# Weights table in every eighth partition with zeros between, and a gather over 128 partitions: a one-core kernel on Trainium2

## The chip, the core and the metric

The kernel runs on one core of a Trainium2 chip. The metric is device time in microseconds. The kernel before took 100.32 us (median of 3 runs, 100.08 to 100.53). A profiled execution gives the span from the first to the last record and the whole device time of that same execution.

## What is computed

Two residual layers are applied to x, of shape 32 x 32 x 512 (32 samples, 32 rows each, 512 features), all in float32; the mask is int32:

```python
# layer 0: W is 512 x 512, mask is 32 x 512 x 512 of 0 and 1, coeff has 32 entries
output = einsum('bsi,oi->bso', x, W) + b
sign = 2 * mask - 1
x = x + output + einsum('bsi,bio->bso', x, sign) * coeff[:, None, None]
# layer 1: weights is 16 x 32 x 32, condition has 32 entries of 0 to 15
Wc = weights[condition]
x = x + einsum('bct,bcd->bdt', x, Wc)
```

The mask is 32 x 1 MB and is by far the largest input.

## The kernel before

The kernel is one block with hand-written instruction lists for each engine, tied by semaphores. Samples go in 8 groups of 4.

SyncE issues nearly all transfers in one order: W (L143), the first half of x (L144), then mask after mask into `raw`, a ring of 8 slots of 1 MB (`load_mask`, L137), with the second half of x after the third mask (L148). From the ninth mask on, each issue waits until VectorE has converted the mask that had the slot (`signs`, L136). The last two masks come in six pieces (L151). Behind them in the same queue stand the stores of the groups (L141, L156, L158).

ScalarE issues four small transfers at the start (L182 to L185): the conditions, the coefficients, the bias, and the table of layer 1, `cw`, 64 KB. `cw` is laid over two slots of `x1` that are first written by sample 4. After these four, ScalarE copies transposed W and x out of PSUM (L188, L192), the bias (L197), and each sample's layer-0 result into `x1` (`evacuate`, L205).

VectorE sets `ones` (L235), folds the identity into `ident_c` (L237), prepares the row of conditions (L241 to L247), copies halves of W and x (L252, L265), builds `onehot` from the condition row that TensorE broadcast to all partitions in `mix[0]` (L257; `kq` holds the partition's number), converts each mask to plus or minus the coefficient (`convert`, L277, into `sgn`), turns the gathered weights (`turn_weights`, L290) and finishes each group (L295). GpSimd makes the identity (L164, L166) and `kq` (L168), and later adds the identity to the gathered weights (L174).

TensorE transposes W and x (L342 to L360), starts sample 0, broadcasts the bias (L418), then does the gather: two calls (four matmul passes in the trace) at L428 that select, for each sample, the 32 x 32 matrix of its condition. The stationary operand is `onehot` (16 partitions x 128 columns), the moving one is `cw`, read with a step of 32 elements between neighbouring columns, 512 columns a pass. Then samples follow: `linear` (L381) with W, `signed` (L386) with the converted mask, into four bands of 32 output rows each, and per group the second layer (L401). Sample 1 follows directly on the gather. The column sums (L451) come once, ahead of the second layer of group 0.

Of the kernel before, what the change touches and what calls it, by code (L numbers as in the profile page):

```python
# [7 lines left out]
ALU = mybir.AluOpType  # L8
# [3 lines left out]
P = 128  # L12


def cond_resid_kernel(
# [17 lines left out]
    B, S, D = x.shape  # L33
    NCOND, C, _ = weights.shape
    T = D // P
# [2 lines left out]
    SLOTS = 2 * BG  # L38
    LAST = G - 1
    HALF = D // 2  # L40

    PIECES = [(2, 0, 2 * D), (2, 2 * D, 4 * D),
              (3, 0, 2 * D), (3, 2 * D, 3 * D), (3, 3 * D, 3 * D + HALF), (3, 3 * D + HALF, 4 * D)]
    assert S == C == 32 and T == BG == 4 and G % 2 == 0 and B * S == 2 * T * P and 2 * NCOND == C
# [5 lines left out]
    cw_v = weights.rearrange("n c d -> n (c d)")  # L50

    with ExitStack() as ctx:
        def sb(name, shape, dt=F32):
            return ctx.enter_context(nc.sbuf_tensor(name, shape, dt))

        def pb(name, shape):
            return ctx.enter_context(nc.psum_tensor(name, shape, F32))

        def sem(name):
            return ctx.enter_context(nc.semaphore(name))  # L60
# [6 lines left out]
        x1 = sb("x1", [P, SLOTS, D])  # L67

        w_in = x1[:, 0:T, :]
        cw = x1[0:NCOND, T:T + C * C // D, :].rearrange("n a e -> n (a e)")  # L70
        y = sb("y", [P, G, D])
        wT = sb("wT", [P, T * D])
        w2 = sb("w2", [P, B, C])
# [3 lines left out]
        kq = sb("kq", [P, 1])  # L77
# [5 lines left out]
        bias_all = sb("bias_all", [P, D])  # L83
        twice_c = sb("twice_c", [P, B])
        minus_c = sb("minus_c", [P, B])
        onehot = sb("onehot", [NCOND, T, B])

        acc = [pb(f"acc{n}", [P, D]) for n in range(BG)]
        mix = [pb(f"mix{n}", [P, D]) for n in range(2)]
# [5 lines left out]
        w_landed = sem("w_landed")  # L95
        x_landed = [sem(f"x_landed{n}") for n in range(2)]
        small_landed = sem("small_landed")
        cw_landed = sem("cw_landed")
        ident_zero = sem("ident_zero")
        ident_ready = sem("ident_ready")  # L100
# [8 lines left out]
        onehot_ready = sem("onehot_ready")  # L109
# [22 lines left out]
        @block.sync  # L132
        def _(sp):
            def load_mask(b):
                if b >= SLOTS:
                    sp.wait_ge(signs, b - SLOTS + 1)  # L136
                sp.dma_start(raw[:, b % SLOTS, :], mask_v[b, :, :]).then_inc(mask_landed[b % SLOTS], 16)  # L137

            def store(g):
                sp.wait_ge(y_ready, g + 1)  # L140
                sp.dma_start(out_v[g, :, :], y[:, g, :]).then_inc(stored, 16)  # L141

            sp.dma_start(w_in, w_v).then_inc(w_landed, 16)  # L143
            sp.dma_start(x_in[:, 0, :], x_v[0, :, :]).then_inc(x_landed[0], 16)  # L144
            for b in range(B - 2):
                load_mask(b)
                if b == 2:
                    sp.dma_start(x_in[:, 1, :], x_v[1, :, :]).then_inc(x_landed[1], 16)  # L148
            for n, (j, lo, hi) in enumerate(PIECES):
                sp.wait_ge(signs, B - SLOTS - BG + j + 1)  # L150
                sp.dma_start(raw[:, BG + j, lo:hi], mask_v[BG * LAST + j, :, lo:hi]).then_inc(piece_landed[n], 16)  # L151

            for g in range(LAST):
                store(g)
            sp.wait_ge(y_ready, LAST + 1)
            sp.dma_start(out_v[LAST, 0:P - S, :], y[0:P - S, LAST, :]).then_inc(last_stored, 16)  # L156
            sp.wait_ge(y_ready, LAST + 2)
            sp.dma_start(out_v[LAST, P - S:P, 0:HALF], y[P - S:P, LAST, 0:HALF]).then_inc(last_stored, 16)  # L158
            sp.wait_ge(last_stored, 48)
            sp.wait_ge(stored, 16 * LAST)  # L160
# [19 lines left out]
        @block.scalar  # L180
        def _(act):
            act.dma_start(cond_row[:, :], cond.unsqueeze(0)).then_inc(small_landed, 16)  # L182
            act.dma_start(row[:, B:2 * B], coeff.unsqueeze(0)).then_inc(small_landed, 16)
            act.dma_start(bias_row[:, :], bias.unsqueeze(0)).then_inc(small_landed, 16)
            act.dma_start(cw, cw_v).then_inc(cw_landed, 16)  # L185
            for t in range(0, T, 2):
                act.wait_ge(wT_done, t + 1)
                nc.scalar.activation(wT[:, D * t:D * t + D], acc[t][:, :], ACT.Copy).then_inc(wT_act, 1)  # L188

            def copy_x(n, t):  # L190
                act.wait_ge(xtr_done, T * n + t + 1)
                nc.scalar.activation(xT[:, t, D * n:D * n + D], xtr[n][t][:, :], ACT.Copy).then_inc(xT_act, 1)  # L192

            copy_x(0, 0)
            copy_x(0, 2)
            act.wait_ge(bias_done, 1)
            nc.scalar.activation(bias_all[:, :], mix[0][:, :], ACT.Copy).then_inc(bias_ready, 1)  # L197

            def evacuate(b):
                g, j = b // BG, b % BG  # L200
                act.wait_ge(acc_done, b + 1)
                if j == 0 and g >= 2:

                    act.wait_ge(mix_done, g - 1)
                nc.scalar.activation(x1[:, b % SLOTS, :], acc[j][:, :], ACT.Copy).then_inc(x1_ready, 1)  # L205

            def convert_piece(n, lo, hi):
                j = PIECES[n][0]
                b = BG * LAST + j
                act.wait_ge(piece_landed[n], 16)  # L210
                act.wait_ge(acc_done, b - SLOTS + 1)
                nc.scalar.activation(sgn[:, BG + j, lo:hi], raw[:, BG + j, lo:hi], ACT.Identity,  # L212
                                     bias=minus_c[:, b:b + 1], scale=twice_c[:, b:b + 1]).then_inc(signs_act, 1)

            for b in range(3):
                evacuate(b)
            copy_x(1, 0)
            copy_x(1, 2)
            for b in range(3, B - 3):
                evacuate(b)  # L220
            convert_piece(0, 0, 2 * D)
            evacuate(B - 3)
            convert_piece(2, 0, D)
            convert_piece(4, 3 * D, 3 * D + HALF)
            evacuate(B - 2)
            act.wait_ge(acc_done, B)
            nc.scalar.activation(x1[:, SLOTS - 1, 0:HALF], acc[3][:, 0:HALF], ACT.Copy).then_inc(x1_ready, 1)
            act.wait_ge(acc_done, B + 1)
            nc.scalar.activation(x1[:, SLOTS - 1, HALF:D], gat[0][:, 0:HALF], ACT.Copy).then_inc(x1_ready, 1)
            act.wait_ge(y_ready, LAST + 3)  # L230
            act.dma_start(out_v[LAST, P - S:P, HALF:D], y[P - S:P, LAST, HALF:D]).then_inc(last_stored, 16)

        @block.vector
        def _(dve):
            nc.vector.memset(ones[:, :], 1.0).then_inc(ones_ready, 1)  # L235
            dve.wait_ge(ident_ready, 1)
            nc.vector.tensor_reduce(ident_c[:, :], ident[:, :].rearrange("p (k c) -> p c k", c=C),  # L237
                                    AX_X, ALU.add).then_inc(table_step, 1)
# [11 lines left out]
            def copy_w(t):  # L250
# [3 lines left out]
            copy_w(1)  # L254
            dve.wait_ge(bc_done, 1)
            dve.wait_ge(kq_ready, 1)
            nc.vector.tensor_scalar(onehot[:, :, :], mix[0][0:NCOND, 0:B].unsqueeze(1).to_broadcast([NCOND, T, B]),  # L257
                                    kq[0:NCOND, 0:1], None, ALU.is_equal).then_inc(onehot_ready, 1)
            nc.vector.tensor_scalar(twice_c[:, :], mix[0][:, B:2 * B], 2.0, None, ALU.mult).then_inc(coeff_ready, 1)
            nc.vector.tensor_scalar(minus_c[:, :], mix[0][:, B:2 * B], -1.0, None, ALU.mult).then_inc(coeff_ready, 1)  # L260
            copy_w(3)
# [252 lines left out]
```

## Time and profile before

| | |
|---|---|
| median of 3 runs | 100.32 us (100.08 to 100.53) |
| the profiled execution, whole | 100.22 us |
| its span | 98.4 us |
| TensorE matmul busy | 85.7 us (87%) |
| VectorE busy | 55.3 us (56%) |
| ScalarE busy | 27.2 us (28%) |
| GpSimd busy | 4.0 us (4%) |
| bytes moved | 38.96 MB, mean 396 GB/s |
| mean granted TensorE clock | 0.965 of full |

Busy is time with an instruction in flight; register, branch, semaphore and DMA-issuing instructions don't count. Ends of matmuls are modelled. A strip of 40 digits divides the span into slices of 2.46 us, each digit the busy share in tenths (9 is 90% or more). PEclk is the clock that TensorE was granted: 1.00 is its level of 2.4 GHz, 0.50 that of 1.2 GHz. The DMA share is the mean busy share of the core's 16 DMA engines; packets are cut to stretches roughly, so a short stretch can read a little over 1.

### The profile page before, as it was taken

The numbers are of one execution on the slowest core, as the hardware profiler recorded it, in microseconds if no ns is written. First come the engines' busy times: TensorE is split into PE (matmuls) and PEld (weight loads), VectorE is DVE, ScalarE is ACT, GpSimd is POOL, SyncE is SP. The second block draws the span as 40 slices with busy tenths as digits, with TensorE's granted clock in tenths as the row PEclk, the third lists the DMA queues.
The fourth block names the chain that finished last, engine by engine and source line by source line (L and its number), as shares of the span: only waits on it lengthen the run. The fifth ranks groups of instructions, "written<-read, shape, count | busy, mean of one in ns | idle before, by whom it ended". The sixth has DMA issues, their size and how long they took to land.

```text
span 98.4 us, 1603 instructions
## 1 busy us (share of the span) xinstructions
PE 85.7 (87%) x678; PEld 33.1 (34%) x678; DVE 55.3 (56%) x61; ACT 27.2 (28%) x44; POOL 4.0 (4%) x8
## 2 busy tenths in 40 slices
PE   0069996999999999999999999999977987799960
PEld 0068993221228225532233223323211221123410
DVE  2022228915605991299996755575558555853860
ACT  1402222220026234022242242234222222227720
POOL 3000000000660000000000000000000000000000
PEclk9999999985579999999999999999999999999999
DMA  2999999999999999999999999999999999999974
GB/s 40 390 377 400 416 426 426 420 420 423 426 413 420 423 426 420 416 423 416 423 420 420 420 416 420 423 426 426 410 416 420 426 423 420 400 416 383 399 286 126
DMA packets 6876, 38.96 MB, mean 396 GB/s; under 512 B 805, under 2 KB 1125, under 8 KB 2646
## 3 DMA queue, kind: packets, MB, share of 16 engines
q1 hardware_dynamic: 6784, 38.77, 96.5%
q8 instruction: 5, 0.08, 0.3%
q10 hardware_dynamic: 86, 0.10, 0.3%
q14 instruction: 1, 0.01, 0.0%
HBM read 36.77 MB, written 2.10 MB: 395 GB/s over the span
## 4 chain that ended last, share of the span: by engine, by line
PE 44%; DMA 40%; DVE 11%; issue 2%; DVEq 1%
DMA raw<-in_mask_Bx4096x_ik_dram 35%; PE acc L386 11%; PE acc L381 10%; DVE sgn L277 9%; DMA x<-in_L_cond_W_dram 5%; PE gat L428 4%; PE acc L345 3%; PE mix L401 3%; PE acc L342 2%; PE mix L360 2%; PE gat L451 2%; PE acc L360 2%; PE acc L343 2%; DVE y L295 2%; PE mix L418 1%
## 5 line engine op out<-in xcount | busy, mean ns | idle before, releaser
L277 DVE TENSOR_SCALAR sgn<-raw,twice_c,minus_c 128x2048 f32<-128x2048 int32 x30 | 39.4, 1342 | 14.2 <-DMA raw<-in_mask_Bx4096x_ik_dram 10.7
L386 PE MATMUL acc<-sgn,xT 128*32 128x512 f32 (+1 forms) x256 | 34.3, 603 | 2.8 <-DVE sgn L277 2.7
L381 PE MATMUL acc<-wT,xT 128*32 128x512 f32 (+1 forms) x256 | 34.4, 614 | 0.9 <-DVE xT L265 0.9
L205 ACT ACTIVATE x<-acc 128x512 f32<-128x512 f32 x31 | 18.5, 598 | 49.8 <-PE acc L386 49.8
L386 PEld LDWEIGHTS acc<-sgn,xT 128*32 128x32 f32 x256 | 7.8, 112 | 25.2 <-issue 12.6
L381 PEld LDWEIGHTS acc<-wT,xT 128*32 128x32 f32 x256 | 8.2, 113 | 20.7 <-issue 20.6
L401 PE MATMUL mix<-x,w2r 128*32 128x512 f32 x62 | 8.4, 594 | 0.0
L342 PE MATMUL acc<-ident,x 128*128 128x128 f32 x8 | 2.8, 447 | 5.8 <-DMA x<-in_L_cond_W_dram 5.8
L295 DVE SCALAR_TENSOR_TENSOR y<-bias_all,w2r,mix 128x512 f32<-128x512 f32 (+1 forms) x8 | 5.9, 742 | 1.9 <-PE mix L401 1.9
L252 DVE COPY wT<-acc 128x512 f32<-128x512 f32 x2 | 1.4, 692 | 5.5 <-PE acc L345 2.8
L342 PEld LDWEIGHTS acc<-ident,x 128*128 128x128 f32 x8 | 2.2, 328 | 5.8 <-issue 5.8
L174 POOL TENSOR_TENSOR w2r<-w,ident_c 128x1024 f32<-128x1024 f32 x1 | 3.2, 3192 | 23.8 <-DVE w L290 23.8
L290 DVE STREAM_TRANSPOSE w<-gat 128x512 f32<-128x512 f32 x2 | 1.9, 1028 | 3.1 <-PE gat L428 3.1
L428 PE MATMUL gat<-x,onehot 16*128 16x512 f32 x4 | 3.7, 1049 | 0.0
L345 PE MATMUL acc<-ident,x 128*128 128x128 f32 x12 | 3.4, 423 | 0.0
L285 DVE TENSOR_SCALAR sgn<-raw,twice_c,minus_c 128x512 f32<-128x512 int32 (+2 forms) x4 | 2.3, 580 | 1.9 <-PE acc L386 1.2
L188 ACT ACTIVATE wT<-acc 128x512 f32<-128x512 f32 x2 | 1.2, 598 | 7.5 <-PE acc L345 7.5
L401 PEld LDWEIGHTS mix<-x,w2r 128*32 128x32 f32 x62 | 1.9, 110 | 3.6 <-issue 3.6
L212 ACT ACTIVATE sgn<-raw,minus_c,twice_c 128x1024 f32<-128x1024 int32 (+2 forms) x3 | 2.7, 885 | 1.5 <-DMA raw<-in_mask_Bx4096x_ik_dram 1.5
L265 DVE COPY xT<-gat 128x512 f32<-128x512 f32 x1 | 0.7, 692 | 4.2 <-PE gat L360 4.2
L345 PEld LDWEIGHTS acc<-ident,x 128*128 128x128 f32 x12 | 2.5, 223 | 0.1
L343 PE MATMUL acc<-ident 128*128 128x128 f32 x8 | 2.5, 417 | 0.0
(46 smaller groups left out, 34.5 us busy)
## 6 DMA issues: line engine op xcount, KB each, us to landing
raw<-in_mask_Bx4096x_ik_dram SPq DMA_DIRECT2D x30, 1024.0 KB, 17.4
sgn<-in_x_dram SPq DMA_DIRECT2D x2, 1024.0 KB, 11.4
out_dram<-y SPq DMA_DIRECT2D x7, 256.0 KB, 9.0
raw<-in_mask_Bx4096x_ik_dram SPq DMA_DIRECT2D x3, 512.0 KB, 17.4
x<-in_L_cond_W_dram SPq DMA_DIRECT2D x1, 1024.0 KB, 4.9
raw<-in_mask_Bx4096x_ik_dram SPq DMA_DIRECT2D x1, 256.0 KB, 17.6
raw<-in_mask_Bx4096x_ik_dram SPq DMA_DIRECT2D x2, 128.0 KB, 17.4
out_dram<-y SPq DMA_DIRECT2D x1, 192.0 KB, 2.1
```

The source lines that it names most:

```text
L174: nc.gpsimd.tensor_tensor(w2r[:, :, 0:BG * C].rearrange("p g (b d) -> p g b d", b=BG), w2[:, :, :].rearrange("p (g b) d -> p g b d", b=BG) ...
L205: nc.scalar.activation(x1[:, b % SLOTS, :], acc[j][:, :], ACT.Copy).then_inc(x1_ready, 1)
L277: nc.vector.tensor_scalar(sgn[:, b % SLOTS, :], raw[:, b % SLOTS, :], twice_c[:, b:b + 1], minus_c[:, b:b + 1], ALU.mult, ALU.add).then_in ...
L295: nc.vector.scalar_tensor_tensor(y[p0:p1, g, lo:hi], bias_all[p0:p1, lo:hi], w2r[p0:p1, g, BG * C:BG * C + 1], bank, ALU.mult, ALU.add).th ...
L342: nc.tensor.matmul(to, block_w, ident[:, :], start=True, stop=False)
L343: last = nc.tensor.matmul(to, ident[:, :], ident[:, :], start=False, stop=True)
L345: last = nc.tensor.transpose(to, block_w, ident[:, :])
L360: last = nc.tensor.transpose(xtr[n][t][:, :].rearrange("p (i r) -> p r i", r=T)[:, r, :], x_in[:, n, D * r:D * r + D].rearrange("p (a t) - ...
L381: nc.tensor.matmul(bank[S * t:S * t + S, 0:w], x_of(g, j, t), wT[:, D * t + lo:D * t + lo + w], start=True, stop=False)
L386: return nc.tensor.matmul(bank[S * t:S * t + S, 0:w], x_of(g, j, t), sgn[:, slot, D * t + lo:D * t + lo + w], start=False, stop=True)
L401: return nc.tensor.matmul(bank[S * j:S * j + S, 0:w], w2r[:, g, C * j:C * j + C], x1[:, (BG * g + j) % SLOTS, lo:lo + w], start=True, stop ...
L428: last = nc.tensor.matmul(gat[n][:, :], onehot[:, :, :].rearrange("n t b -> n (t b)"), cw.rearrange("n (c d) -> n d c", c=C)[:, n * NCOND: ...
```

## The change

The table's tile `cw` now takes all 128 partitions of the same two `x1` slots. VectorE sets it to zero right after `ones`; ScalarE's load of the table waits for that and writes its 16 rows to partitions 0, 8, 16 and so on. `onehot` takes 128 partitions, and its comparison is made with the condition times 8, so that partition 8n stands for condition n. The two gather calls, whose text is the same, so contract over 128 partitions, of which the 112 between the rows hold zeros in both operands (no condition times 8 equals their number).

```diff
+    GAP = P // NCOND
...
-        cw = x1[0:NCOND, T:T + C * C // D, :].rearrange("n a e -> n (a e)")
+        cw = x1[:, T:T + C * C // D, :].rearrange("n a e -> n (a e)")
...
-        onehot = sb("onehot", [NCOND, T, B])
+        onehot = sb("onehot", [P, T, B])
...
-            act.dma_start(cw, cw_v).then_inc(cw_landed, 16)
+            act.wait_ge(cw_zero, 1)
+            act.dma_start(cw[0:P:GAP, :], cw_v).then_inc(cw_landed, 16)
...
             nc.vector.memset(ones[:, :], 1.0).then_inc(ones_ready, 1)
+            nc.vector.memset(cw, 0.0).then_inc(cw_zero, 1)
...
-            nc.vector.tensor_scalar(onehot[:, :, :], mix[0][0:NCOND, 0:B].unsqueeze(1).to_broadcast([NCOND, T, B]),
-                                    kq[0:NCOND, 0:1], None, ALU.is_equal).then_inc(onehot_ready, 1)
+            nc.vector.tensor_scalar(onehot[:, :, :], mix[0][:, 0:B].unsqueeze(1).to_broadcast([P, T, B]),
+                                    float(GAP), kq[:, 0:1], ALU.mult, ALU.is_equal).then_inc(onehot_ready, 1)
```

## Rows read from the trace of the kernel before

**Rows 1.** The page: the span in 40 slices of 2.46 us.
```profile
PE   0069996999999999999999999999977987799960
PEclk9999999985579999999999999999999999999999
DMA  2999999999999999999999999999999999999974
```
**Rows 2.** Stretches: engines' busy us, PEclk, DMA share, GB/s at each line's end.
```profile
0.00:3.00 3.00, 0.00 (x0) 0.00 (x0) 0.53 (x2) 0.80 (x1) 0.79 (x7) 1.00 0.31 85
3.00:19.60 16.60, 12.95 (x65) 9.93 (x65) 6.98 (x13) 3.47 (x6) 0.00 (x0) 1.00 1.01 412
...
21.40:28.30 6.90, 6.90 (x31) 1.49 (x33) 3.04 (x3) 0.60 (x1) 2.96 (x1) 0.51 1.02 419
28.30:49.00 20.70, 20.70 (x192) 8.65 (x188) 14.14 (x14) 5.98 (x10) 0.23 (x1) 1.00 1.01 421
49.00:84.00 35.00, 32.83 (x300) 9.10 (x296) 22.43 (x20) 10.18 (x17) 0.00 (x0) 1.00 1.01 420
```
**Rows 3.** Mask loads (L137) issued in 42 to 50 us, issue to landing.
```profile
L137 SPq DMA_DIRECT2D raw<-in_mask_Bx4096x_ik_dram x5: 328/328/477, 43.5 to 49.2; - x5
DMA to landing us min/median/max: 11.5/14.0/15.8
```
**Rows 4.** Chain that ended last: start, us, what (pieces from 40.27 us on).
```profile
40.27 1.04 PE mix L401 x8
...
42.10 3.55 DVE sgn L277 x3
...
49.16 15.79 DMA raw<-in_mask_Bx4096x_ik_dram
...
66.35 18.46 DMA raw<-in_mask_Bx4096x_ik_dram
```
**Rows 5.** Timeline of the last microseconds: start, us, engine, line, what.
```profile
89.91 0.81 DVE L285 TENSOR_SCALAR sgn<-raw,twice_c,minus_c 128x1024 f32<-128x1024 int32 x1 [1.20 <-PE acc L386]
...
92.19 0.60 ACT L212 ACTIVATE sgn<-raw,minus_c,twice_c 128x256 f32<-128x256 int32 x1 [0.17 <-DMA raw<-in_mask_Bx4096x_ik_dram]
```
**Rows 6.** Timeline of the first microseconds, the lines ahead of and behind the additions.
```profile
0.82 0.17 DVE L235 MEMSET ones<- 32x128 f32 x1 [0.82 <-PEq L504]
1.50 0.37 DVE L237 TENSOR_REDUCE ident_c<-ident 128x32 f32<-128x128 f32 x1 [0.52 <-POOL ident L166]
1.84 0.34 ACTq L185 DMA_DIRECT2D x<-in_L_cond_weights_dram  x1
2.20 1.28 ACT L188 ACT_TABLE_LOAD   x1 [2.20 <-issue]
5.82 0.17 DVE L241 TENSOR_SCALAR wrap<-cond_row 1x32 f32<-1x32 int32 x1 [3.96 <-DMA bias_row<-in_L_cond_b_dram]
7.69 0.60 ACT L188 ACTIVATE wT<-acc 128x512 f32<-128x512 f32 x1 [4.21 <-PE acc L345]
9.82 0.34 DVE L257 TENSOR_SCALAR onehot<-mix,kq 16x128 f32<-16x128 f32 x1
```
**Rows 7.** DMA: ScalarE's queue (packets, MB, share); the table's load (KB, us to landing).
```profile
q10 hardware_dynamic: 86, 0.10, 0.3%
...
x<-in_L_cond_weights_dram ACTq DMA_DIRECT2D x1, 64.0 KB, 6.3
```
**Rows 8.** VectorE's groups of width 128x512 and 128x2048 (page, part 5; mean ns).
```profile
L277 DVE TENSOR_SCALAR sgn<-raw,twice_c,minus_c 128x2048 f32<-128x2048 int32 x30 | 39.4, 1342 | 14.2 <-DMA raw<-in_mask_Bx4096x_ik_dram 10.7
...
L252 DVE COPY wT<-acc 128x512 f32<-128x512 f32 x2 | 1.4, 692 | 5.5 <-PE acc L345 2.8
```
**Rows 9.** TensorE in the chain around the gather: start, us, line and passes.
```profile
17.57 1.05 PE mix L418 x2
18.62 1.00 PE acc L386 x8
19.62 3.61 PE gat L428 x4
23.23 1.86 PE acc L381 x8
25.09 1.71 PE acc L386 x8
26.80 1.61 PE acc L381 x8
28.41 0.86 PE acc L386 x8
```
**Rows 10.** Stretches of TensorE alone: busy us and passes, PEclk, DMA share, GB/s.
```profile
6.80:15.50 8.70, 8.70 (x44) 1.00 1.02 415
16.50:19.50 3.00, 2.99 (x18) 1.00 1.03 429
19.50:21.40 1.90, 1.90 (x7) 0.99 0.99 414
21.40:23.20 1.80, 1.80 (x7) 0.50 1.00 414
23.20:28.30 5.10, 5.10 (x29) 0.51 1.02 421
28.30:29.20 0.90, 0.90 (x12) 1.00 0.99 419
```

More of the change, by code:

```diff
@@ L97, in cond_resid_kernel @@
         small_landed = sem("small_landed")
+        cw_zero = sem("cw_zero")
         cw_landed = sem("cw_landed")
```

## The prediction, made before the changed kernel was run

> **What bounds the kernel now.** I read the strip of 40 slices first. TensorE looks full, but so does the DMA row, in every slice from the third to the last but two [rows 1]. Two full resources can't both be the bound, so the next view is the table by stretches. TensorE has 20.7 of 20.7 us busy in 28.3 to 49 us and only 32.8 of 35.0 afterwards, so it is behind in the first stretch and has caught up by the second; the DMA engines stand at a share of 1.01 and 420 GB/s in both, and also in the stretch in which TensorE's clock is at half [rows 2]. The rate of the transfers doesn't change with the state of the compute engines. The bound is the transfer of about 37 MB that must come in.
>
> TensorE and VectorE can hurt this only by handing back a ring slot so late that the SyncE queue runs empty. How near that comes is read from the time from issue to landing of the mask loads: the longer it is, the more stands ahead. The thinnest place of the steady part is the load issued at 43.5 us, in the group of five with a minimum of 11.5 us [rows 3]. Its own 1.05 MB take 1.05/0.421 = 2.5 us at the rate of [rows 2], so some 9.0 us of other loads stood ahead of it. That is my reserve: compute work ahead of 43.5 us may come 9 us later, or any amount earlier, before the DMA engines notice.
>
> The chain that ended last says the same in its second half: it goes from TensorE and VectorE at 40 to 49 us into one mask transfer of 15.8 us and another of 18.5 us [rows 4]. A reader could take its first half as proof that work ahead of 40 us is critical. It isn't: a transfer that lands 15.8 us after its issue, where 2.5 us would do, was waiting in a queue for the rest. The end is the last piece of mask, converted from 92.19 us with 0.17 us of waiting for its transfer [rows 5], and 98.4 - 92.2 = 6.2 us of work on it and stores. Neither of these holds anything of the change.
>
> **The change part by part.** It touches work at 1 to 2 us, at 9.8 us and from 19.6 us on.
>
> The memset on VectorE. Its kind and width, 128 x 1024, isn't in the trace. Ones of 32 x 128 took 0.17 us [rows 6], which scaled by 8 is 1.36 us and my upper bound; the lower is 0.69 us, the price of a 128x512 copy out of PSUM [rows 8]. The nearest in width is the 128 x 1024 conversion at 0.81 us [rows 5]; I take 0.8, which agrees with half of the 1.34 us of a 128x2048 conversion plus a fixed part [rows 8]. VectorE's `ones` ends at 0.99 us, so the memset ends at 1.8 us (at the latest 2.35). Behind it on VectorE stands the fold of the identity, 0.37 us, now at 1.50 us and then at 1.8 to 2.35; then VectorE waits for the small rows until 5.82 us [rows 6]. So 3.1 us or more of that 3.96 us wait remain: path cost nothing, with the wait as its cover; without cover it would be 0.8 us of compute against the 9 us reserve.
>
> A page prices this memset alone: the Trainium skill, "VectorE: DVE Perf Modes", section "Zero memsets can be issued as uint32", says that a memset takes one cycle per element. Estimated from that page, 1024 elements would take 1.07 us, and the sum would be the same; no run here shows it yet.
>
> ScalarE's new wait. The table's load is issued at 1.84 us now [rows 6]. The wait lets it go at 1.8 to 2.35 us plus the hand-over, so it moves by 0 to 0.6 us. Queued behind it on ScalarE is only the 1.28 us load of the activation table, and the first copy comes at 7.69 us after an idle 4.21 us [rows 6]: nothing. The three small loads that VectorE needs stand ahead of the wait. The table landed 6.3 us after issue, at 8.1 us [rows 7]; the gather wants it at 19.6 us [rows 9], a cover of 11.4 us. The bytes are the same, 64 KB in 16 rows; ScalarE's whole queue used 0.3% of the DMA engines, 0.3 us of span in 86 packets [rows 7]. Where the rows land may alter this a little; I bound it at 0.1 us less (a third of that queue) and at 0.3 us more (all of it a second time), and take 0.
>
> `onehot` goes from 16 to 128 partitions at 128 elements each, and one more arithmetic step in the same instruction. The 16-partition form took 0.34 us [rows 6]. Bounds: 0 and another 0.34 us, hidden as TensorE wants it 9 us later; I take 0. The two coefficient rows behind it, which the first conversions need at 16.3 us, have the same cover.
>
> The gather. Four passes take 3.61 us, 0.90 each, where samples' passes run 8 in 0.86 to 1.0 us [rows 9]. At unchanged stream length I hold the passes at 0.9 us each. The bounds are half of that (a plain pass of the bias broadcast took 1.05/2 = 0.53 us [rows 9], so a gain of about 1.5 us) and twice (3.6 us more). Both stay far inside the 9 us reserve.
>
> What may change is the clock. TensorE was busy without a gap from 16.5 us, at the full level, 2.4 GHz; at 21.4 us, during the gather, the granted clock fell to 0.50, 1.2 GHz, and it came back at about 28.3 us, when samples had run for 5 us [rows 10]. What came before the fall is the 1-row bias broadcast and the 16-row gather; 8.7 us of transposes with 128 rows at a like pace never lost it [rows 10]. So few rows are the suspect, and 128 may cure it. Price: the 32 passes from 23.23 us took 1.86 + 1.71 + 1.61 + 0.86 = 6.04 us, and at the full level four blocks of 0.86 are 3.44 [rows 9]. The cure is worth 2.6 us of TensorE at 29 us. The gather's own passes took the same 0.9 us on either side of the fall, so I give them none of it. Where do the 2.6 us go? Samples 3 to 7 and the ring slots come up to 2.6 us earlier, mask loads are issued up to 2.6 us earlier and stand 2.6 us longer in a queue that never was empty. The next limit is the DMA, at once.
>
> A rule speaks against that cure. The Trainium skill, "TensorE: Matmul & The Clock Gate", section "Why this matters for your kernels", ties clock drops in mid-kernel to idle gaps between bursts of matmuls. By that rule rows of zeros would do nothing, and the sum by either is the same. This trace disagrees with it as the whole story: in 19.5 to 21.4 us 1.90 of 1.90 us were busy, and then the clock fell [rows 10].
>
> Sum: 98.4 of span + 0 (memset) + 0 (wait, load) + 0 (onehot) + 0 (gather and clock, absorbed) + 1.82 outside of the span = 100.22 us, the profiled execution's time. The median of before stands 0.1 above it; I forecast on the median: 100.3 us.
>
> **The rivals.** (a) The clock is held and the gain reaches the end: 100.3 - 2.6 = 97.7 us. For it: the chain that ended last runs through TensorE up to 41 us [rows 4]. Against: the 9 us of queued loads [rows 3] and the constant 420 GB/s [rows 2]; a load issued earlier can't land earlier. Chance 0.04, and 0.02 more for a smaller gain.
>
> (b) The edit doesn't do what it says to the clock: the fall comes anyway, since the 1-row broadcast or the wide-stepped read causes it. For it: that broadcast stands 2 us ahead of the gather. Then nothing on TensorE moves, 100.3 us. This splits the forecast (clock held 0.6, not held 0.27) but not the time.
>
> (c) Slower: the scattered table load costs more on the one resource that is full. Place: ScalarE's queue at 2 to 9 us, between W, x and the first masks. Price: 0.3 us x 16 engines / 86 packets = 56 ns of one engine per packet [rows 7]; were each 4 KB row cut into 16 pieces instead of one, 240 more packets would cost 240 x 0.056 / 16 = 0.84 us, 101.1 us. It decides from 0.5 us, that is some 143 more packets. Against: each row stays 4 KB in one stretch on both sides. Chance 0.05.
>
> (d) The gather or the table comes so late that the ring drains: it needs more than 9 us beyond now (the table after 28.6 us instead of at 8.1), and each further microsecond costs one. Twice the gather's length gives 0 by this reckoning. Chance 0.02.
>
> **How the numbers follow.** The forecast, DMA-bound with either clock, has 0.87, (a) 0.06, (c) 0.05, (d) 0.02. Within 0.5% (about what a measurement of this kernel can tell from no change) is 99.8 to 100.8 us. Three runs of before spread over 0.45 us; the load's price gives -0.1 to +0.3. The range is 99.8 to 100.8: it holds the forecast's own cases and leaves out 0.13. Faster by over 0.5% 0.06, within 0.87, slower 0.07.
>
> **What would show each step.** Memset 0.7 to 1.36 us, and VectorE still waiting for the small rows at 5.8 us. Table landed before 10 us. The gather near 3.6 us for four passes. The granted clock at 1.00 through 21 to 28 us if few rows were the cause, and then sample 3 some 2.6 us earlier. Mask loads with issue-to-landing minima of 11.5 to 14 us, DMA share still 1.0 from 3 to 92 us, the last piece at 92.2 us, a tail of 6.2 us. The forecast is wrong if the DMA share of before hides idle time that an earlier issue can fill, which would show as an earlier last piece, or if the table's queue takes over 0.8% of the DMA engines.

## The result and the profile after

The changed kernel took 99.74 us (median of 14 runs, 99.52 to 99.98), beside 100.09 us for the kernel before on the same chips (14 runs). The ratio is 0.9958, with a 95% interval of 0.9945 to 0.9971: 0.42% or 0.42 us faster (the two medians by themselves are 0.35 us apart, well inside that interval). That is less than the 0.5% of the forecast's "same", but it is clear of zero, and the time lies 0.06 us under the range. The forecast was no change at all, so 0.4 us have to be found.

The page of the changed kernel, strips and totals; they answer to [rows 1]:

```profile
span 98.0 us, 1604 instructions
...
PE   0069969999999999999998798779877987799960
...
PEclk9999999999999999999999999999999999999999
DMA  1999999999999999999999999999999999999974
```

The fall of the clock is gone, and TensorE shows small gaps from about 51 us on, where before they began at about 71. The DMA row is as full as before. The stretches show where time went. First the changed kernel (us, engines' busy times, PEclk, DMA share, GB/s), to be held against [rows 2]:

```profile
3.00:19.60 16.60, 12.87 (x67) 8.62 (x68) 7.50 (x13) 4.54 (x7) 0.00 (x0) 1.00 1.01 421
...
21.40:28.30 6.90, 6.90 (x60) 3.27 (x64) 4.97 (x6) 2.39 (x4) 3.21 (x1) 1.00 1.02 420
28.30:49.00 20.70, 20.70 (x196) 7.47 (x192) 14.01 (x13) 5.98 (x10) 0.00 (x0) 1.00 1.01 420
49.00:84.00 35.00, 29.88 (x264) 7.40 (x260) 21.46 (x18) 8.39 (x14) 0.00 (x0) 1.00 1.01 421
```

Three of the four rates are as they were, within 1 GB/s. In 3.0 to 19.6 us 412 GB/s became 421. At that rate the missing 9 GB/s over 16.6 us are 9 x 16.6 / 421 = 0.35 us. Taken microsecond by microsecond, the kernel before:

```profile
5.00:6.00 1.00, 0.22 (x1) 0.25 (x2) 0.17 (x1) 0.00 (x0) 0.00 (x0) 1.00 0.97 391
6.00:7.00 1.00, 1.00 (x5) 1.00 (x6) 0.35 (x2) 0.00 (x0) 0.00 (x0) 1.00 1.00 315
7.00:8.00 1.00, 1.00 (x7) 1.00 (x6) 0.00 (x0) 0.31 (x1) 0.00 (x0) 1.00 1.02 360
```

and the changed one:

```profile
5.00:6.00 1.00, 0.14 (x1) 0.17 (x1) 0.00 (x0) 0.00 (x0) 0.00 (x0) 1.00 0.92 371
6.00:7.00 1.00, 1.00 (x5) 1.00 (x6) 0.45 (x3) 0.00 (x0) 0.00 (x0) 1.00 1.07 451
7.00:8.00 1.00, 1.00 (x7) 1.00 (x5) 0.07 (x1) 0.23 (x1) 0.00 (x0) 1.00 0.97 402
```

Before, the DMA engines were fully busy at 6 to 8 us and moved 315 and 360 GB/s: busy, but slow. (A stretch of one microsecond reads up to some 40 GB/s off by the cut alone, as those from 8 to 20 us do in all these traces; these two lie beyond that.) Over the three microseconds it was 1.07 MB against 1.22 MB, and the 0.16 MB between are 0.38 us at 420 GB/s. This is when the table's load lands (6.3 us after 1.84 before, 5.8 us after 2.09 now).

The trace also keeps the length of every packet, that is of every single piece that a DMA engine moves, and these show whose time it was. The table's own 16 packets of 4 KB took 0.16 us each in both kernels. The 8 KB packets of SyncE's queue take 0.31 us each almost everywhere. Before, those that started between 6 and 8 us took 0.39 us on average and up to 0.60; in the changed kernel they took 0.31. All of them from 4 to 15 us together had, beyond 0.313 us a packet and shared over 16 engines, 0.42 us before and 0.07 us after. So the load was not slow itself; the x and the masks beside it were.

The last piece of mask, 92.19 us before [rows 5], comes 0.35 us earlier, and the work behind it is of the same length:

```profile
91.84 0.60 ACT L216 ACTIVATE sgn<-raw,minus_c,twice_c 128x256 f32<-128x256 int32 x1 [0.21 <-DMA raw<-in_mask_Bx4096x_ik_dram]
```

The edits themselves, in the changed kernel's timeline (to be held against [rows 6]):

```profile
1.14 0.91 DVE L240 MEMSET x<- 128x1024 f32 x1 [0.16 <-issue]
...
2.09 0.56 ACTq L189 DMA_DIRECT2D x<-in_L_cond_weights_dram  x1
2.67 1.28 ACT L192 ACT_TABLE_LOAD   x1 [2.67 <-DVE x L240]
...
9.88 0.34 DVE L262 TENSOR_SCALAR onehot<-mix,kq 128x128 f32<-128x128 f32 x1
```

And TensorE with the first transfers in the chain that ended last, against [rows 4] and [rows 9]:

```profile
17.77 3.62 PE gat L433 x4
21.39 1.00 PE acc L386 x8
22.38 0.86 PE acc L391 x8
...
24.96 0.68 PE mix L365 x4
...
29.09 15.62 DMA raw<-in_mask_Bx4096x_ik_dram
```

The gather's four passes took 3.62 us (3.61 before), and the four blocks behind it took 1.00 and three times 0.86, where before they took 6.04 in all. The transposes of x that follow, at 24.96 us here, started before at

```profile
29.27 0.68 PE mix L360 x4
```

that is 4.31 us later. Of these, 1.85 were there ahead of the gather (19.62 against 17.77): the transposes of W and x went faster in this trace. That isn't the change's doing, since over the traces of this case the gather starts anywhere from 17.5 to 19.6 us, also in kernels with equal TensorE code up to it. The held clock is the other 2.46 us. The chain leaves TensorE for the mask transfers at 29 us and no longer at 49. None of the 4.31 us is to be found at the end, which moved by the 0.35 of the transfers.

### The profile page after: what moved, and what is told of

It is laid out like the page before. It is cut to its first block, busy times and chain, and to the rows that moved or that the text cites. A ratio compares the mean times of both kernels' runs of the same rounds, so it can differ in the third digit from the quotient of the medians.

```text
span 98.0 us, 1604 instructions
## 1 busy us (share of the span) xinstructions
PE 82.3 (84%) x678; PEld 30.2 (31%) x678; DVE 56.7 (58%) x62; ACT 27.3 (28%) x44; POOL 4.0 (4%) x8
## 4 chain that ended last, share of the span: by engine, by line
DMA 59%; PE 29%; DVE 8%; issue 1%; DVEq 1%
DMA raw<-in_mask_Bx4096x_ik_dram 54%; PE acc L391 7%; DVE sgn L282 6%; PE acc L386 5%; DMA x<-in_L_cond_W_dram 5%; PE gat L433 4%; PE acc L350 2%; PE acc L347 2%; PE mix L365 2%; PE mix L406 2%; PE acc L365 1%; PE acc L348 1%; DVE y L300 1%; PE mix L423 1%; PE gat L365 1%
## 5 line engine op out<-in xcount | busy, mean ns | idle before, releaser
L391 PE MATMUL acc<-sgn,xT 128*32 128x512 f32 (+1 forms) x256 | 33.6, 590 | 5.7 <-DVE sgn L282 5.7
L386 PE MATMUL acc<-wT,xT 128*32 128x512 f32 (+1 forms) x256 | 32.8, 586 | 0.9 <-DVE xT L270 0.9
L209 ACT ACTIVATE x<-acc 128x512 f32<-128x512 f32 x31 | 18.5, 598 | 51.3 <-PE acc L391 51.2
L391 PEld LDWEIGHTS acc<-sgn,xT 128*32 128x32 f32 x256 | 7.1, 109 | 28.3 <-DVE sgn L282 19.4
L347 PE MATMUL acc<-ident,x 128*128 128x128 f32 x8 | 2.7, 429 | 5.9 <-DMA x<-in_L_cond_W_dram 5.9
L433 PE MATMUL gat<-x,onehot 128*128 128x512 f32 x4 | 3.7, 1054 | 0.0
L350 PE MATMUL acc<-ident,x 128*128 128x128 f32 x12 | 2.8, 360 | 0.0
L456 PEld LDWEIGHTS gat<-ones,w2r 32*128 32x128 f32 x16 | 1.9, 186 | 0.8 <-issue 0.8
## 6 DMA issues: line engine op xcount, KB each, us to landing
raw<-in_mask_Bx4096x_ik_dram SPq DMA_DIRECT2D x30, 1024.0 KB, 18.5
raw<-in_mask_Bx4096x_ik_dram SPq DMA_DIRECT2D x3, 512.0 KB, 17.4
raw<-in_mask_Bx4096x_ik_dram SPq DMA_DIRECT2D x2, 128.0 KB, 17.4
```

Source lines behind the costliest of these rows:

```text
L347: nc.tensor.matmul(to, block_w, ident[:, :], start=True, stop=False)
L350: last = nc.tensor.transpose(to, block_w, ident[:, :])
L386: nc.tensor.matmul(bank[S * t:S * t + S, 0:w], x_of(g, j, t), wT[:, D * t + lo:D * t + lo + w], start=True, stop=False)
L391: return nc.tensor.matmul(bank[S * t:S * t + S, 0:w], x_of(g, j, t), sgn[:, slot, D * t + lo:D * t + lo + w], start=False, stop=True)
L433: last = nc.tensor.matmul(gat[n][:, :], onehot[:, :, :].rearrange("n t b -> n (t b)"), cw.rearrange("n (c d) -> n d c", c=C)[:, n * NCOND: ...
```

## The experiments

Three explanations were open. **Placement**: 16 rows of 4 KB that go to 16 neighbouring partitions slow the other transfers that run beside them, and rows that stand apart do so less. **Clock or gather**: the 128 rows bring the gain through TensorE. **Issue time**: the load leaves 0.25 us later and misses a collision. All ratios are to the kernel before on the same chip. How the transfers fared is given as above, in slowed packets: the time that the 8 KB packets from 4 to 15 us took beyond 0.313 us each, over 16 engines (0.42 us before, 0.07 after).

**The changed kernel with the rows side by side.** Contraction over 128 partitions, memset and wait stay.

```diff
-    GAP = P // NCOND
+    GAP = 1
-            act.dma_start(cw[0:P:GAP, :], cw_v).then_inc(cw_landed, 16)
+            act.dma_start(cw[0:NCOND, :], cw_v).then_inc(cw_landed, 16)
```

> This is the changed kernel with the table's 16 rows in partitions 0 to 15 again; memset, wait and the contraction over 128 partitions stay. Placement theory (16 neighbouring rows slow the transfers beside them; the 8 KB packets of the big loads took long at 6 to 8 us before): the gain is gone, ratio to the kernel before 0.999 to 1.001, with 315 to 370 GB/s at 6 to 8 us. Gather or clock theory (the 128 rows bring the gain, by whatever way): ratio 0.996 as the changed kernel, granted clock 0.99 or more.

Measured: 100.14 us, ratio 1.001 (0.9999 to 1.002), granted clock 1.0. Its stretches:

```profile
6.00:7.00 1.00, 1.00 (x6) 1.00 (x6) 0.52 (x3) 0.00 (x0) 0.00 (x0) 1.00 1.18 389
7.00:8.00 1.00, 1.00 (x7) 1.00 (x6) 0.00 (x0) 0.42 (x1) 0.00 (x0) 1.00 0.85 291
```

The clock is held and the gain is gone; the dip is back (291 GB/s), and so are the slowed packets (0.39 us). That the clock was held is to be seen in the passes too: from the end of the gather to the next transposes, four blocks took 3.58 us, as in the changed kernel.

```profile
22.03 1.00 PE acc L386 x8
...
25.61 0.68 PE mix L365 x4
```

The 128 rows keep the clock up and are worth nothing in time. Placement alone was put back, so placement carries the gain: 1.001 against 0.9958, some 0.5 us.

**Every second partition, 32 rows.**

```diff
-    GAP = P // NCOND
+    GAP = 2
+    ROWS = GAP * NCOND
-        cw = x1[:, T:T + C * C // D, :].rearrange("n a e -> n (a e)")
+        cw = x1[0:ROWS, T:T + C * C // D, :].rearrange("n a e -> n (a e)")
```

> Table rows in every second partition of the first 32, contraction over 32 partitions. Placement theory: ratio 0.996, no dip at 6 to 8 us, as far as it is enough that no more than two of the rows stand in one group of four partitions. Clock theory: few rows again, so the granted clock falls in or behind the gather to a mean of 0.965 or so, and the ratio is 0.999 to 1.001.

Measured: 99.94 us, ratio 0.999 (0.998 to 1.0), granted clock 0.964. The clock part came as said: 32 rows don't hold it.

```profile
17.60:19.00 1.40, 1.40 (x6) 1.00 1.01 421
19.00:21.00 2.00, 2.00 (x3) 0.55 1.02 422
21.00:26.00 5.00, 5.00 (x25) 0.50 1.03 423
```

Those are TensorE's stretches, busy us and passes, PEclk, DMA share, GB/s: it falls within the gather again. The time missed the placement theory's value and lies at the edge of the clock theory's range: by its interval between nothing and half of the gain is there. But the rates at 6 to 8 us are 430 and 373 GB/s and the slowed packets 0.18 us, between the two kernels, so that this run doesn't speak for the clock; that a gain needs no held clock is shown by the run without a load below. Two rows in one group of four partitions may be less good than one, which the series of threes below takes up.

**The memset and the wait alone**, on the kernel before:

```diff
+            act.wait_ge(cw_zero, 1)
             act.dma_start(cw, cw_v).then_inc(cw_landed, 16)
...
+            nc.vector.memset(cw, 0.0).then_inc(cw_zero, 1)
```

> The kernel before with the memset of the table's 16 partitions and ScalarE's wait for it, and nothing else. Issue-time theory (the load goes out 0.25 us later and so misses W and the first masks at a bad moment): ratio 0.996, no dip. Placement theory: 0.999 to 1.001, dip moved by 0.2 us or so. Clock theory: 1.000, clock near 0.965.

Measured: 100.2 us, ratio 1.0015 (1.0003 to 1.0028), 365 and 279 GB/s at 6 to 8 us. Issue time falls: the later load digs the same hole (slowed packets 0.46 us). The wait itself gains nothing; by the interval it costs 0.03 to 0.28 us.

**No load of the table**, on the kernel before; the memset stands for it.

```diff
-            act.dma_start(cw, cw_v).then_inc(cw_landed, 16)
...
+            nc.vector.memset(cw, 0.0).then_inc(cw_landed, 16)
```

> The kernel before without the table's load; the gather runs on a zeroed table of 16 partitions, so layer 1 lacks its gathered matrices. Placement theory: the load's whole price is its 64 KB at 420 GB/s, 0.16 us, and the 0.35 us that it costs its neighbours: 0.5 us less, ratio 0.995. Clock theory: the 16-row gather is still there, so only the bytes are saved, 0.16 us, ratio 0.998.

Measured: 99.45 us, ratio 0.9942 (0.9925 to 0.9959), clock 0.965. The load's whole price in the kernel before is thus 0.58 us, where its 64 KB at 420 GB/s would be 0.16; with the 0.42 us of slowed packets these make the same. Spread over every eighth partition it costs 0.9958 - 0.9942, some 0.16 us: about its bytes, as near as the two intervals tell. It gained this at clock 0.965, so the clock isn't needed for it. (The expectations below go by medians instead: 0.65 us for the load before, 0.3 for the spread one.)

**The load at another time**, 16 neighbouring partitions, behind ScalarE's first copy of W:

```diff
-            act.dma_start(cw, cw_v).then_inc(cw_landed, 16)
             for t in range(0, T, 2):
                 act.wait_ge(wT_done, t + 1)
                 nc.scalar.activation(wT[:, D * t:D * t + D], acc[t][:, :], ACT.Copy).then_inc(wT_act, 1)
+                if t == 0:
+                    act.dma_start(cw, cw_v).then_inc(cw_landed, 16)
```

> The kernel before with the table's load issued behind ScalarE's first copy of W, at about 8.3 us instead of 1.8 us; 16 neighbouring partitions, no wait on a memset. Placement theory: the dip to 315 GB/s goes from 6 to 8 us to where the rows now land, 9 to 14 us, and the time stays, ratio 0.999 to 1.001. Rival (collision with W or the small loads at the start): no dip, ratio 0.996.

Measured: 100.1 us, ratio 0.9992 (0.9976 to 1.0008). Stretches (us, PEclk, DMA share, GB/s):

```profile
6.00:8.00 2.00, 1.00 1.02 430
10.00:11.00 1.00, 1.00 1.05 442
11.00:12.00 1.00, 1.00 1.08 307
12.00:13.00 1.00, 1.00 0.90 356
```

The hole at 6 to 8 us is filled and a like one stands at 11 to 13 us, where only masks and x are under way (slowed packets 0.31 us). The hole goes with this load and not with W or the start.

**The same late load to every eighth partition** (the changed kernel, with wait and load moved as above):

> The changed kernel with the wait and the table's load issued behind ScalarE's first copy of W, at about 8.3 us. Placement theory: where it goes decides, not when: ratio 0.995 to 0.997, no dip at 11 to 13 us where the late load to neighbouring rows had 307 GB/s. Rival (a load at this time costs the same wherever it goes, or the later time is free of cost by itself): 0.999 as the late load to neighbouring rows.

Measured: 99.75 us, ratio 0.9961 (0.9947 to 0.9974), clock 1.0:

```profile
10.00:11.00 1.00, 1.00 0.99 418
11.00:12.00 1.00, 1.00 1.05 446
12.00:13.00 1.00, 1.00 1.01 348
```

The time is as expected; "no dip" isn't quite, since one microsecond has 348 GB/s. Over the two it is 397 GB/s on average against 332, with slowed packets of 0.12 us against 0.31. The two late kernels differ in placement (and in memset and rows, which the first run priced at nothing): 0.9992 against 0.9961.

**Three more loads, placed in four ways.** To the changed kernel, three further loads of the same table into space that isn't used yet:

```diff
+            for to in (scrap[0:NCOND, 0, :], scrap[0:NCOND, 1, :], spare[0:NCOND, :]):
+                act.dma_start(to, cw_v).then_inc(scrap_landed, 16)
```

with `0:NCOND` (neighbours), `0:2 * NCOND:2`, `0:4 * NCOND:4` or `0:P:GAP` (every eighth).

> The changed kernel with three more loads of the same 64 KB table behind the first, into spare space, each to 16 neighbouring partitions. Placement theory: each costs what the table's load costs in the kernel before, 0.65 us by the run without a load (0.16 us of it bytes), so 1.9 us more than the changed kernel: 101.6 us, ratio 1.015, and a dip in the transfer rate several microseconds long. Rival (the dip is a matter of one collision with W's landing, not of where rows go): three times 0.16 us of bytes, 100.2 us, ratio 1.001.

> The same three loads, each to every eighth partition. Placement theory: each costs 0.16 us of bytes and at most 0.15 us of slowed neighbours (changed kernel against no load: 0.3 us), together 0.5 to 0.9 us: 100.2 to 100.6 us, ratio 1.001 to 1.006, about 1 us under the three with neighbouring rows. Rival (collision): the same time as the three with neighbouring rows.

> The changed kernel with three more loads of the 64 KB table, each to every second of the first 32 partitions. Neighbouring rows gave 1.0155, every eighth 1.0062. By the port table of the Trainium skill, page SBUF - State Buffer, every second of 32 and every eighth of 128 both reach 8 ports with two rows each. If that count alone decides: ratio 1.006. If rows within one group of four partitions hinder each other beyond it: between, 1.008 to 1.012.

> The same with each load to every fourth of the first 64 partitions: no two rows in one group of four, again 8 ports with two rows each by that table. Port count alone: 1.006. If the group of four decides: 1.006 too, with every second above it. If the reach over the upper 64 partitions decides: as every second, above 1.008.

| three more loads to | ratio to before | 95% interval | per load, over 0.9958 | slowed packets, in all |
|---|---|---|---|---|
| 16 neighbouring partitions | 1.0155 | 1.013 to 1.018 | 0.66 us | 1.37 us |
| every second of 32 | 1.0093 | 1.0074 to 1.0113 | 0.45 us | 0.74 us |
| every fourth of 64 | 1.006 | 1.0046 to 1.0074 | 0.34 us | 0.49 us |
| every eighth of 128 | 1.0062 | 1.0042 to 1.0081 | 0.35 us | 0.45 us |

The fourth column is (ratio - 0.9958)/3 x 100 us. The fifth, less the 0.07 us of the changed kernel, comes to 0.43, 0.22, 0.14 and 0.13 us a load; with the 0.16 us of the bytes these are 0.59, 0.38, 0.30 and 0.29 us. All but 0.04 to 0.07 us of each price is thus the load's bytes and the packets that it slows. Three of the times came as expected; every eighth lies just over its range of 1.001 to 1.006. 64 KB to neighbours cost 0.66 us, as the run without a load says from the other side (0.58). Every eighth costs 0.35 here and 0.16 there; by the two intervals of that pair 0.16 may be nothing or 0.4, and these loads also run beside each other. The rates beside neighbours:

```profile
7.00:8.00 1.00, 1.00 1.20 332
8.00:9.00 1.00, 1.00 1.05 209
9.00:10.00 1.00, 1.00 0.93 254
10.00:11.00 1.00, 1.00 0.97 254
```

and beside every eighth:

```profile
7.00:8.00 1.00, 1.00 1.05 373
8.00:9.00 1.00, 1.00 1.01 328
9.00:10.00 1.00, 1.00 1.03 356
10.00:11.00 1.00, 1.00 1.04 434
```

Beside neighbours up to half the rate is lost at a DMA share near 1. Every fourth does as well as every eighth, so the reach over the upper 64 partitions adds nothing. Every second does less well. By the two intervals that is only just so, but the slowed packets say the same (0.74 us against 0.49), and so does the table's own load (0.999 against 0.9958). Two of its rows fall into one group of four partitions; that this is the reason, and not that its rows reach over 32 partitions and no further, wasn't tried apart.

The Trainium skill, page "SBUF — State Buffer", section "Door 1: The DMA port swizzle", says that a transfer's bandwidth depends on how many of 16 ports its partitions reach, four neighbours sharing one. By its table 16 neighbours reach 4 ports and the three other placements 8 each. The order of the runs agrees with it for neighbours against the rest, though what they show is a price paid by the other transfers. That every second costs 0.45 us and every fourth 0.34 at the same count of ports, the count alone doesn't explain, and there the measurement decides.

**Two loads of 8 rows, each row in a group of four of its own.**

```diff
+            act.dma_start(cw[0:GAP * H:GAP, :], cw_v[0:H, :]).then_inc(cw_landed, 16)
+            act.dma_start(cw[P // 2:P // 2 + GAP * H:GAP, :], cw_v[H:NCOND, :]).then_inc(cw_landed, 16)
```

(GAP = 4, H = 8, `kq` starting at 32 again in the upper half.)

> The changed kernel with the table in two loads of 8 rows, to partitions 0, 4 to 28 and 64, 68 to 92, so that each row has a group of partitions by itself. Placement theory in the form of the page on SBUF (each of the 16 ports then gets one row instead of two rows on 8 ports): 0.1 us under the changed kernel or equal, ratio 0.994 to 0.996. If neighbourhood alone counts: as the changed kernel, 0.996, or a little more for the second issue, 0.997.

Measured: 100.08 us, ratio 0.9995 (0.9978 to 1.0011), clock 1.0. A miss in the time, though not in the transfers: the rate at 6 to 8 us is good, 434 and 410 GB/s, and the slowed packets are 0.08 us, as in the changed kernel. Some 0.15 us of the loss stand outside of the span: the time less the span has a median of 1.96 us here and of 1.76 to 1.83 in the changed kernel and all the other runs. The rest, some 0.2 us, stays open. The second issue is one more of 0.64 us on ScalarE, and the two loads may be dealt to the DMA engines otherwise than one of 16 rows, and neither was tried apart.

**The memset first**, ahead of `ones`, so that the load's wait ends sooner:

> The changed kernel with the memset of the table's tile ahead of that of ones, so that ScalarE's wait ends at about 1.8 us and not at 2.1. The wait alone gave 1.0015 on the kernel before. If that was a cost of the later issue: ratio 0.994 to 0.995. If it was scatter of the measurement: 0.996.

Measured: 99.73 us, ratio 0.9967 (0.9956 to 0.9979). The load went out at 1.96 us, 0.13 earlier. No better than the change, so the wait is worth nothing that these runs can tell. No run with the whole computation beat the changed kernel clearly.

## Why the prediction was right and where it was wrong

**Memset, wait, onehot: right.** The memset took 0.91 us, between the bounds 0.69 and 1.36. I took 0.8; the estimate from the Trainium skill, page "VectorE: DVE Perf Modes", section "Zero memsets can be issued as uint32", was 1.07, and the measured time lies midway between the two and decides. The load went out at 2.09 us, 0.25 later. `onehot` took 0.34 us for 128 partitions as for 16. VectorE still waited 4.02 us for the small rows, which landed at 6.48 us and not at 5.82, but TensorE took up the row made from them only at 9.2 us. The run with neighbouring rows holds all three edits and cost 0.2 us at the most (1.001, up to 1.002), the one with memset and wait alone (1.0015) under 0.3 us, and the one with the memset first (0.9967) found nothing to win there.

**Gather and clock: right in size and in where it went.** The gather kept its length. The clock held through it, and the four blocks behind it took 3.57 us and not 6.04, which is 2.46 us where I had said 2.6. They were taken up by the queue as said: mask loads wait 18.5 us in the median from issue to landing, 17.4 before, and the run with neighbouring rows at clock 1.0 (ratio 1.001) shows that a held clock is worth nothing in this kernel. Rival (b), that the fall comes anyway from the 1-row broadcast or the wide-stepped read, fell: both are still there. So did, as the whole story, the rule quoted in the prediction that clock drops follow idle gaps: TensorE was busy without a gap in both kernels, and the clock fell only in the one without the rows of zeros.

**One reading beneath it was wrong.** I said that 8.7 us of transposes were at the full level, since PEclk reads 1.00 there [rows 10]. Their passes say otherwise. From the chain that ended last, before:

```profile
11.29 0.85 PE acc L345 x4
```

and after:

```profile
10.71 0.48 PE acc L350 x4
```

The same four passes took 0.85 and 0.48 us with PEclk at 1.00 in both. The first clock record of these traces stands at 14.5 us before and at 9.1 us after, and just there the pace of the passes doubles in each; ahead of it 1.00 stands where there is no record. So that column isn't to be trusted at the start of a trace, and the comparison of transposes with the gather proved little: most of the 8.7 us went at half the pace. The experiments made the point that it couldn't: 16 and 32 rows let the clock fall (means of 0.948 to 0.983 over all their executions), and 128 rows kept it (0.978 to 1.0), also where the 16 non-zero ones were neighbours.

**The step that failed: the price of the table's load.** I set its change at 0, with a bound of 0.1 us for a gain, "a third of that queue", and looked for danger only on the slower side, in packets. Measured, the place of its rows is worth 0.4 to 0.5 us: 0.58 us for the load before (ratio 0.9942 without it) and 0.16 after, or 1.001 against 0.9958 where nothing but the place differs. The error was to price the load by the DMA time of its own queue (0.3%, unchanged at 0.3% after), where its cost stood in the slowed transfers of the other queue, 0.42 us before and 0.07 after. I had taken a DMA share of 1.01 for a full rate. The lost time was in [rows 2] to be read: 412 GB/s in the stretch with the load and 420 in those without, 8 x 16.6 / 420 = 0.32 us. I named the 420 and passed over the 412. The sign that I had given for a wrong forecast did come, an earlier last piece (91.84 us), but not by idle time hidden in the DMA share: by packets that were slow while busy.

**The bound: right.** The DMA limits this kernel, and that is why 0.35 us of transfer rate at 6 us arrive in full at 98 us, while 4.3 us of TensorE at 25 us don't arrive at all. Rival (a) was rightly held unlikely. The 0.02 that stood beside it for a smaller gain was for one by way of TensorE, and the gain came by way of the transfers. Rival (c) named the right place, ScalarE's queue among the first loads, and had the sign wrong.

## What to carry to other kernels

In a kernel bound by transfers, look at GB/s and not only at the DMA share, microsecond by microsecond: a hole at full share can be a transfer that hinders others. A small load of 16 rows of 4 KB into neighbouring partitions was such a one here (other sizes weren't tried); putting its rows in every eighth partition (with zeros between, where a contraction reads them) costs one memset. And before a faster TensorE or a held clock is sought, see whether its time could arrive: here 2.5 us of it bought nothing.

## What was not expected of the hardware

- 64 KB in 16 rows to neighbouring partitions cost 0.58 to 0.66 us beside a stream of 420 GB/s, some 4 times their bytes. In the kernel before the load's own packets kept their 0.16 us, while the 8 KB packets beside them took up to 0.60 us and not 0.31. With three such loads more the rate of all fell to 209 GB/s for a microsecond at full DMA share.
- Rows in every second partition cost 0.45 us a load, in every fourth 0.34.
- TensorE's granted clock fell in the gather with 16 rows (0.965 over the span) and with 32 (0.964) and stayed with 128 (1.0), of which 112 held zeros, although TensorE was busy without a gap in all.
- PEclk at 1.00 at the start of a trace beside passes that went at half the pace, up to the first clock record at 14.5 us (before) and 9.1 us (after).
